# One tile fewer on TensorE and one more on GpSimd in every third step of the edge network's first phase

**Trace summary.** The page is one execution under the profiler, slowest core; times in us unless marked ns, Lnnn a source line. Parts: engine busy times, 40 slices in busy tenths (PEclk is TensorE's granted clock), DMA queues, the critical chain, the costliest instruction groups (busy, mean ns, idle before and its releaser), DMA issues. The chain is left out here.

```text
span 6971.0 us, 151546 instructions
## 1 busy us (share of the span) xinstructions
PE 5640.4 (81%) x42929; PEld 4058.9 (58%) x42929; DVE 6145.5 (88%) x7353; ACT 3039.0 (44%) x5027; POOL 4916.5 (71%) x4693
## 2 busy tenths in 40 slices
PE   5566776777766399997999799979997896968885
PEld 2333333333333266664788678867886896955553
DVE  7999999999999777775999799979997996969996
ACT  4566666666666133332444344434443000015553
POOL 8877777677776566665777677767776676767775
PEclk8888889888898699998999899989998998979998
DMA  4344444544445333432544355534553333422221
GB/s 128 124 151 156 155 153 154 158 151 155 157 151 154 101 99 99 100 99 72 115 118 116 83 112 117 116 85 111 117 117 86 70 77 53 77 46 52 53 53 35
DMA packets 828461, 754.18 MB, mean 108 GB/s; under 512 B 309932, under 2 KB 573443, under 8 KB 828128
## 3 DMA queue, kind: packets, MB, share of 16 engines
q1 hardware_dynamic: 451696, 349.41, 20.2%
q10 hardware_dynamic: 239904, 314.25, 12.8%
q0 software_dynamic: 136784, 89.56, 9.2%
HBM read 431.74 MB, written 320.93 MB: 108 GB/s over the span
## 5 line engine op out<-in xcount | busy, mean ns | idle before, releaser
L664 POOL DMA_INDIRECT xg<-node_table,idx x3196 | 3051.8, 955 | 1237.3 <-issue 894.7
L965 PE MATMUL psum<-kw_sb,arena 128*128 128x256 f32 x6528 | 1821.2, 381 | 0.0
L917 PE MATMUL psum<-arena 128*128 128x144 bf16 x22644 | 1546.6, 227 | 76.8 <-ACT arena L782 32.2
L917 PEld LDWEIGHTS psum<-arena 128*128 128x128 bf16 x22644 | 1460.5, 98 | 182.9 <-issue 123.9
L1286 DVE TENSOR_REDUCE arena<-arena 128x64 f32<-128x1024 f32 x1020 | 1233.4, 1209 | 206.3 <-PE psum L935 206.0
L1277 DVE TENSOR_TENSOR arena<-psum,xg 128x1024 f32<-128x1024 f32 x1020 | 1238.3, 1214 | 97.0 <-DMA xg<-node_table,idx 54.6
L965 PEld LDWEIGHTS psum<-kw_sb,arena 128*128 128x128 f32 x6528 | 1002.9, 191 | 387.8 <-issue 98.4
L547 POOL DMA_INDIRECT xg<-in_x_rep,idx x816 | 917.6, 1125 | 243.5 <-issue 201.4
L1121 DVE TENSOR_TENSOR_SCAN arena<-arena 128x512 f32<-128x512 f32 x816 | 1021.4, 1312 | 44.8 <-POOL arena L558 44.8
L852 PE MATMUL psum<-arena,wa_sb 128*128 128x512 f32 x816 | 586.9, 860 | 523.1 <-DVE arena L1097 507.9
L791 ACT COPY arena<-psum 128x128 f32<-128x128 f32 x714 | 187.9, 263 | 1705.9 <-PE psum L942 1650.6
(11 more groups left out here) (203 smaller groups left out, 6152.1 us busy)
## 6 DMA issues: line engine op xcount, KB each, us to landing
softmax_sums<-arena ACTq DMA_DIRECT2D x204, 1024.0 KB, 5.7
arena<-edge_hidden SPq DMA_DIRECT2D x612, 256.0 KB
arena<-start_mask SPq DMA_DIRECT2D x204, 256.0 KB, 4.1
edge_hidden<-arena ACTq DMA_DIRECT2D x204, 256.0 KB
xg<-node_table,idx POOLq DMA_INDIRECT x3196
running_sums<-arena ACTq DMA_DIRECT2D x714, 64.0 KB
arena<-src_key SPq DMA_DIRECT2D x408, 96.0 KB
arena<-ef_parts SPq DMA_DIRECT2D x1224, 21.0 KB
```

Source lines behind the costliest of these rows:

```text
L664: pool.indirect_dma_start(xg3[:, b, k * F:(k + 1) * F], None, tables[p], bass.IndirectOffsetOnAxis(ap=idx3[:, b, k:k + 1], axis=0)).then_i ...
L917: last = te.matmul(ps_g(p, b, k), hot[b][:, (j * m + k) * P:(j * m + k + 1) * P], xs[part][:, j * GF:(j + 1) * GF], start=(j == 0 and part ...
L965: te.matmul(o, hb[q][:, k * P:(k + 1) * P], kw3_sb[:, :], start=True, stop=False)
```

**Old kernel.**

| | before |
|---|---|
| median of 3 runs | 6968.39 us (6968.34 to 6971.14) |
| profiled execution, its own time | 6972.81 us |
| its span in the profile | 6971.0 us |
| TensorE (matmul) busy | 5640.4 us, 81% |
| VectorE busy | 6145.5 us, 88% |
| ScalarE busy | 3039.0 us, 44% |
| GpSimd busy | 4916.5 us, 71% |

**Task.**

```python
def _kernel_net(edge_attr, kW1, kb1, kW2, kb2, kW3, kb3):
    h = jax.nn.gelu(edge_attr @ kW1 + kb1)
    h = jax.nn.gelu(h @ kW2 + kb2)
    return h @ kW3 + kb3
w = _kernel_net(edge_attr, ...).reshape(-1, LATENT, LATENT)
...
for i in range(DEPTH):                                  # 4
    msg = jnp.einsum('ei,eio->eo', nodes[src], w)
    agg = jax.ops.segment_sum(msg, dst, num_segments=n)
    agg = agg * inv_deg
    nodes = jax.nn.gelu(agg + nodes @ root_W[i] + root_b[i])
```

**Patch.** In phase 1 the steps with buffer set 2, one in three (34 of 102), gather one tile on TensorE in place of two, and seven on GpSimd in place of six. The loads of indices and keys, the one-hot matrices, the pick and the semaphore counts follow from the same function. The other steps and phases keep their numbers.

```diff
 def tiles_by_pe(p, b=0):
     if plain(p):
         return 6 if b == 2 else 5
-    return 2 if p == 1 else 3
+    if p == 1:
+        return 1 if b == 2 else 2
+    return 3
 
 
 def tiles_by_pool(p, b=0):
     return R - tiles_by_pe(p, b)
```

**Outcome.** New time over old: 0.9972, so close to no change.

| | before | after |
|---|---|---|
| median | 6971.31 us (10 runs, 6968.34 to 6974.6) | 6952.41 us (10 runs, 6948.72 to 6956.66) |
| ratio, with its 95% interval | | 0.9972 (0.9964 to 0.9981) |
| span of the profiled execution | 6971.0 us | 6950.8 us |
| TensorE matmuls in the profile | 42929 | 42623 |
| GpSimd gathers from the node table | 3196 | 3230 |

The kernel became 18.9 us faster, 0.3%. TensorE has 306 matmuls fewer, which is 34 x 9, and GpSimd has 34 gathers more.

The account below looks back on a forecast made before the run. The prediction took TensorE to bound phase 1: nine fewer matmuls save 0.56 us in each of 34 steps, 19 us, with GpSimd's added gather free, so 6968.4 - 19 = 6949.4 us, range 6945 to 6958 us.

Parts of the forecast that it names:

- TensorE sets the pace: Phase 1, 2800 to 3100 us: TensorE busy all 300 us at full clock, VectorE 226 us, GpSimd 203 us.
- The price of one matmul: Gather matmuls in a phase 1 step: 18 take 1.12 us, 62 ns each; nine fewer save 0.56 us, 34 times.
- the seventh gather would be free: GpSimd in phase 1: 19 gathers of 1.26 us need 23.9 us in three steps, below TensorE's 24.7 us.
- the two shorter steps make up for the long one: GpSimd's long step may delay the next gather a little; buffers filled three steps ahead let the shorter steps recover it.
- The way to a slower kernel: 1.20 us before a step's first gather is fixed: GpSimd 26.6 us against 25.3, giving 7013 us; slower by over 0.2%: 0.04.
- One side remark: VectorE's one-hot and pick work halves in every third step of phase 1, off the path as VectorE idles a quarter.
- The level: Whole kernel: 6968.4 us before, less 19 us, gives 6949.4 us.

**Why the prediction was right.**

The main cause is TensorE's room. Between 2800 and 3100 us, inside phase 1, TensorE is busy without a gap at the full granted clock (1.00), and what is taken from it shortens the step. Nine matmuls of 144 columns fill 0.56 us from their first start to the next instruction's, three steps fell from 25.29 to 24.74 us, and 34 such groups give 19 us; the median fell by 18.9 us, from 6971.3 to 6952.4 us. With the nine matmuls put back as a repetition, and all else as changed, the kernel took 6974.1 us against 6973.5 us for the kernel before beside it: the saving is gone.

- That TensorE sets the pace was right. It was read from that stretch inside the phase (300 of 300 us busy), not from the profile's page, where VectorE has the larger share of the whole span (88% against 81%). VectorE is busy for 226 us of the 300 there, and it waits about 2 us in each step for TensorE's transpose (185.9 us in 89 waits between 2450 and 3200 us), so it follows.
- The price of one matmul was right: 62 ns, from one start to the next over 18 of them, not the 227 ns that the profile's page gives as the length of one, which counts the drain of the pipeline as well. At 227 ns the sum would have been 69 us. The Trainium skill's page "TensorE: Matmul & The Clock Gate", section "Back-to-back issue gap", gives columns/2.4 + 2.5 ns at the full clock for the gap of an isolated matmul, an estimate of 62.5 ns for 144 columns; the trace agrees, with 0.56 us for nine. The same section puts a real stream with weight loads at about 81 ns for 128 columns. Here each matmul has its own weight load, and the trace shows 62 ns for 144 columns, so the measurement decides.
- That the seventh gather would be free was right, and the margin was the one forecast: in three steps 19 gathers take 19 x 1.26 = 23.9 us of GpSimd, and TensorE takes 24.7 us. With the seventh gather left out, and its rows with it, the kernel took 6953.6 us, a ratio of 0.9972 to the kernel before, the same as with it, and three steps took 24.74 us with it and without. That the two shorter steps make up for the long one was right as well: once GpSimd had caught up, it waited for a free buffer once in a round of three steps, ahead of the long step, and ran its 19 gathers without another wait. The margin is thin: with seven gathers in two of three steps the time was 6965.2 us, and in every step 7008.9 us, as 20 and 21 gathers of 1.256 us say.
- The way to a slower kernel that the prediction named, that the 1.2 us of idle time ahead of a step's first gather are a fixed cost of GpSimd, is not what happens. With seven gathers in every step the gap at the end of a step is 0.30 us like any other. The 1.2 us belong to a wait for VectorE to free a buffer, and they vanish as soon as GpSimd is the one behind.
- One side remark was too large: VectorE's one-hot and pick work in the steps with seven gathers was said to halve. The three one-hot instructions together went from about 0.7 to 0.57 us and the two of the pick from 0.44 to 0.30 us each, about a third off or less for half the columns. It did not matter: with this smaller work kept and the nine matmuls put back, no time was saved.
- The level was 3 us lower in the forecast (6949.4 us) than measured, which is the difference of the two medians of the kernel before, 6968.4 us from three runs and 6971.3 us from ten. The drop from before to after was 19 us in the forecast and in the measurement.

**What to carry to other kernels.**

To balance work between two engines, take from each the spacing of its instructions where it is behind and waits for nothing (here 62 ns for a matmul, 1.256 us for a gather), multiply by the counts over a whole round of buffers, and compare the sums. With one tile moved in a round of three steps, 19 gathers take 23.9 us and TensorE 24.7 us, so it could move for nothing; with a second, 20 gathers take 25.1 us and TensorE 24.2 us, and most of the gain was lost again (6965.2 us). A gap that appears once in a step may be a wait and not a cost; a stretch in which the same engine is late, such as GpSimd at the start of the phase, tells which. A round of three buffers lets single steps be uneven (8.8 us of gathers in a step of 7.9 us) as long as the sum over the round fits.

**What the runs showed of the hardware.**

After a wait GpSimd starts late. In the changed kernel the `scale` that frees the buffer ended at 2919.86 + 1.20 = 2921.06 us, and the gather that it released started at 2921.81 us, 0.75 us later, where the gap between two gathers without a wait is 0.30 us.

```profile
2919.86 1.20 DVE L1279 TENSOR_TENSOR arena<-psum,xg 128x1024 f32<-128x1024 f32 x1
...
2921.81 0.95 POOL L666 DMA_INDIRECT xg<-node_table,idx  x1 [1.19 <-DVE arena L1279]
```

In the 26 such waits of the phase it was 0.74 to 0.77 us. In the kernel before it was the same in 94 waits of 96, so of the 1.2 us ahead of a step's first gather only 0.45 us passed before `scale` had ended. This delay cost nothing here, since between 2450 and 3200 us VectorE never waited for gathered rows.

Rows were used about 2 us after GpSimd had finished with their gather. With seven gathers in every step, VectorE's `scale` waited for rows in 96 steps of 102. At the start of the phase the last gather of the second step ended on GpSimd at 2409.58 us, and `scale` began at 2411.92 us, 2.3 us later; in the middle of the phase the two were 2910.88 and 2912.98 us, 2.1 us apart.

```profile
2408.63 0.95 POOL L666 DMA_INDIRECT xg<-node_table,idx  x1 [0.30 <-issue]
...
2411.92 1.22 DVE L1279 TENSOR_TENSOR arena<-psum,xg 128x1024 f32<-128x1024 f32 x1 [1.16 <-DMA xg<-node_table,idx]
```

```profile
2909.93 0.95 POOL L666 DMA_INDIRECT xg<-node_table,idx  x1 [0.30 <-issue]
...
2912.98 1.22 DVE L1279 TENSOR_TENSOR arena<-psum,xg 128x1024 f32<-128x1024 f32 x1 [3.12 <-DMA xg<-node_table,idx]
```

Over the 96 steps the median was 2.1 us, from 1.3 to 3.1 us; which part of that is the transfer is left open. The Trainium skill's page "DMA: Bandwidth & Descriptors", section "Anatomy of one DMA — SWDGE (gpsimd) path", gives about 2.0 us as the fixed part of such a DMA, setup included. The trace is near it, though the 2.1 us are counted from the end of GpSimd's instruction and run to VectorE's start.
